# Cross-attention and experts: three row loads issued as 120 and 5 partitions

**Trace summary.** One profiled execution on the slowest core, in us unless ns is written; L12 is line 12 of the kernel. 1 busy time (PEld: TensorE's weight loads), 2 busy tenths in 40 slices (PEclk: granted clock), 3 DMA queues, 4 the chain that ended last, 5 costly groups with the idle time before them and its releaser, 6 DMA issues.

```text
span 199.0 us, 3339 instructions
## 1 busy us (share of the span) xinstructions
PE 194.6 (98%) x1194; PEld 161.0 (81%) x1194; DVE 133.8 (67%) x297; ACT 92.6 (47%) x194; POOL 1.7 (1%) x11
## 2 busy tenths in 40 slices
PE   8999999999999999999999999999999999999993
PEld 7846846546556759999999999999999999999993
DVE  0577352346548687696878867887877878878743
ACT  2315546306306675494545534535436345364440
POOL 3000000000000000000000000000000000000000
PEclk9999999999999999999999999999999999999998
DMA  6999999999999999601888692069189860000003
GB/s 230 380 415 409 403 406 407 408 407 410 404 409 415 407 414 416 263 0 7 27 237 134 173 185 12 3 246 112 8 282 77 27 27 0 0 3 0 0 3 92
DMA packets 11312, 41.09 MB, mean 206 GB/s; under 512 B 1376, under 2 KB 2592, under 8 KB 11296
## 3 DMA queue, kind: packets, MB, share of 16 engines
q1 hardware_dynamic: 11168, 40.76, 66.1%
q10 hardware_dynamic: 128, 0.11, 0.2%
HBM read 39.03 MB, written 0.46 MB: 198 GB/s over the span
## 4 chain that ended last, share of the span: by engine, by line
PE 86%; DMA 8%; SPq 3%; DVE 1%; issue 0%; POOL 0%; POOLq 0%
PE scores L946 30%; PE ptb L984 18%; PE ob L946 8%; DMA rows<-ctx_n 8%; PE scores L1082 8%; PE ob L1059 6%; SPq L298 2%; PE tail L854 2%; PE ptb L846 2%; PE mb L864 1%; PE mb L1045 1%; PE ob L911 1%; PE ptb L875 1%; DVE rows L839 1%; PE mb L911 1%; PE ob L901 1%
## 5 line engine op out<-in xcount | busy, mean ns | idle before, releaser
L490 ACT CAST hhi<-rows 128x448 fp32r<-128x448 f32 (+1 forms) x33 | 18.3, 555 | 49.9 <-DVE rows L771 48.0
L776 DVE TENSOR_TENSOR hlo<-rows,hhi 128x448 fp32r<-128x448 f32 (+1 forms) x33 | 20.1, 611 | 16.5 <-ACT hhi L490 16.2
L946 PE MATMUL scores<-x2hi,whi 128*128 128x448 f32 (+1 forms) x114 | 29.6, 341 | 0.0
L946 PE MATMUL scores<-x2hi,wlo 128*128 128x448 f32 (+1 forms) x114 | 29.3, 338 | 0.0
L946 PE MATMUL scores<-x2lo,whi 128*128 128x448 f32 (+1 forms) x114 | 29.2, 337 | 0.0
L662 DVE TENSOR_TENSOR wlo<-ring,whi 128x768 fp32r<-128x768 f32 x28 | 26.8, 958 | 2.2
L403 ACT CAST whi<-ring 128x768 fp32r<-128x768 f32 x28 | 23.2, 830 | 0.0
L1059 PE MATMUL ob<-rows,probsT 125*56 125x256 f32 x192 | 22.0, 381 | 0.2 <-DMA rows<-ctx_n 0.2
L984 PE MATMUL ptb<-hhi,whi 128*128 128x448 f32 x60 | 21.8, 363 | 0.0
L984 PE MATMUL ptb<-hhi,wlo 128*128 128x448 f32 x60 | 21.7, 362 | 0.0
L984 PE MATMUL ptb<-hlo,whi 128*128 128x448 f32 x60 | 21.6, 360 | 0.0
(11 more groups left out here) (207 smaller groups left out, 256.6 us busy)
## 6 DMA issues: line engine op xcount, KB each, us to landing
rows<-ctx_n SPq DMA_DIRECT2D x24, 512.0 KB, 12.7
ring<-ctx_t SPq DMA_DIRECT2D x24, 500.0 KB, 8.2
ring<-wffn SPq DMA_DIRECT2D x14, 768.0 KB, 12.5
rows<-w32T SPq DMA_DIRECT2D x6, 224.0 KB, 11.2
front<-xw SPq DMA_DIRECT2D x1, 768.0 KB, 4.4
first<-wffn SPq DMA_DIRECT2D x1, 768.0 KB, 15.6
first<-wffn SPq DMA_DIRECT2D x2, 384.0 KB, 15.7
wkv<-wproj SPq DMA_DIRECT2D x1, 512.0 KB, 10.3
```

The source lines that it names most:

```text
L490: act.copy(hhi[u % 2][:, t], hid[u % 2][:, t]).then_inc(hhi_done, 1)
L776: dve.tensor_tensor(hlo[u % 2][:, t], hid[u % 2][:, t], hhi[u % 2][:, t].bitcast(F32), ALU.subtract).then_inc(hlo_done, 1)
L946: ins = mm(dst, w[k], xx[:, k, t], start=n == 0, stop=n == 3 * KD - 1)
```

**Old kernel.**

- time, median of 3 (lowest to highest): 200.63 us (200.60 to 201.04)
- the profiled execution's own time: 200.79 us
- its span: 199.0 us
- TensorE matmul busy: 194.6 us (98%)
- VectorE busy: 133.8 us (67%)
- ScalarE busy: 92.6 us (47%)
- moved by DMA: 41.09 MB
- loads of rows: 24, 512 KB each, median 12.7 us from issue to landing

**Task.**

```python
def attention(x, ctx, wq, wk, wv, wo):          # x: layer-normed
    q, k_new, v_new = x @ wq.T, x @ wk.T, x @ wv.T
    k = concatenate([ctx, k_new], axis=1)       # the context serves as keys
    v = concatenate([ctx, v_new], axis=1)       # and as values
    attn = softmax(q @ k.T / 16, axis=-1)
    return (attn @ v) @ wo.T

def experts(x, router_w, gate_w, up_w, down_w): # x: layer-normed, 448 tokens
    w = top_p_weights(softmax(x @ router_w.T), 0.9)
    out = 0
    for e in range(8):                          # 512 hidden channels each
        out += (silu(x @ gate_w[e].T) * (x @ up_w[e].T)) @ down_w[e].T * w[:, e:e + 1]
    return out

x = x + attention(layernorm(x), ctx_2048, ...)
return x + experts(layernorm(x), ...)
```

**Patch.** Of the 24 loads of rows, the first part of batches 0, 2 and 4 is issued as two transfers, of partitions 0 to 119 and of partitions 120 to 124. Partitions 125 to 127 of these parts are not loaded. The other 21 loads keep 128 partitions. The wait for a part counts the transfers that have gone to its semaphore.

```diff
+MOST = 120
+IN_TWO = ((0, 0), (2, 0), (4, 0))
...
         def rows_arrived(eng, b, part):
-            eng.wait_ge(rows_in[b % NSLOTS][part], 16 * (b // NSLOTS + 1))
+            transfers = sum(1 + ((i, part) in IN_TWO) for i in range(b % NSLOTS, b + 1, NSLOTS))
+            eng.wait_ge(rows_in[b % NSLOTS][part], 16 * transfers)
...
                 c = slice(part * GC * D, (part + 1) * GC * D)
-                sp.dma_start(rows[b % NSLOTS][:, c], ctx_n[b, :, c]).then_inc(rows_in[b % NSLOTS][part], 16)
+                for p in (slice(0, MOST), slice(MOST, CP)) if (b, part) in IN_TWO else (slice(0, P),):
+                    sp.dma_start(rows[b % NSLOTS][p, c], ctx_n[b, p, c]).then_inc(rows_in[b % NSLOTS][part], 16)
```

**Effect.** New time over old: 1.0272, so slower.

The kernel takes 206.31 us (median of 5 runs, 205.87 to 206.50) against 200.87 us before (5 runs): ratio 1.0272, 95% interval 1.026 to 1.0284, 5.4 us slower. The range of the prediction ended at 201.15 us.

A forecast was written before the change was run, and what follows sets the result against it. The prediction took the kernel as bound by TensorE, 194.6 of 199.0 us busy. Its sum was 200.63 - 0.09 = 200.54 us; weighing the slower case too, it forecast 200.65 us, range 200.3 to 201.15 us.

The forecast's parts named there:

- What sets the end: End of the kernel: last rows land at 71.81 us, and everything after 72 us is TensorE back to back.
- Rows hold TensorE up in one place only: Before the last weighted sum at 71.95 us: 0.15 us of idle time, the most the change can give back.
- 36 KB less at 407 GB/s, 0.09 us gained: Stream ahead of the last rows: three transfers lose three partitions of 4 KB each, taking 0.09 us off the idle time.
- The three extra issues: On SyncE, which runs some 16 us ahead of the landing: their cost does not surface.
- The way to the other side: Split transfers: five engines carry one packet more, last rows 0.48 us later, 201.1 us; chance 0.22 for slower by over 0.2%.

**Why the prediction was wrong.**

**The main cause.** Splitting the loads by partitions, as 120 and 5, made packets slower, those of the split loads and those of the transfers around them. A packet of 4,000 or 4,096 bytes usually takes 0.16 us; in the three stretches where the split parts pass, over half of these packets (724 of 1,272) now took more than 0.2 us. The engines stay busy (DMA share 1.02 to 1.03) while the stream falls from 406 to 410 GB/s to 278 to 312 GB/s around each of the three split loads, 5.2 us lost in all, and the kernel takes 206.31 in place of 200.87 us. The packets themselves account for it: the net sum of their time beyond 0.16 us each, for packets started between 12 and 70 us and divided by sixteen engines, is 6.0 us after and 0.6 us before. The same three loads cut by columns, with 128 partitions in each half, kept the rate and the time (ratio 1.001).

That the place of landing can do this was shown by two kernels that loaded the three parts whole and behind each of them four extra transfers of the same eight rows: landing on every fourth partition the stream kept 407 to 412 GB/s (202.05 us), on eight neighbouring ones it fell to 373 to 379 GB/s (203.49 us). For the shapes 120 and 5 themselves landing is the explanation that fits, and it is not shown: their rows may also be read from memory in another order, and no run changed the one without the other for them. The picture behind it is that rows go to other engines than in a transfer of 128 partitions, so that several engines write into one small group of partitions at a time.

The Trainium skill has a rule for each half of this picture. Its page "DMA: Bandwidth & Descriptors", section "Why a DMA increments its semaphore by 16 and not by 1", gives a transfer to the largest number of engines up to sixteen that divides the slowest dimension of both its sides: fifteen for 120 rows, five for 5. The traces do not show which engine moved a packet, so this is not shown here. Its page "SBUF — State Buffer", section "Door 1: The DMA port swizzle", says that an aligned group of four neighbouring partitions, and the four that lie 32 above them, share one DMA port. The pair of loads of eight rows agrees with it (every fourth partition kept its rate, neighbours lost it).

Point by point:

- **What sets the end: right.** The prediction tied the end of the kernel to the landing of the last rows. It is tied to it: from that landing to the end it is 127.2 us before (71.81 to 199.0) and after (77.53 to 204.7), and also in the kernel whose extra loads of eight rows land on every fourth partition (72.71 to 199.9). A delay of the stream passes through in full.
- **Rows hold TensorE up in one place only: true before, not after.** The 0.15 us of idle time there bounds what a faster stream can give. For a slower stream there is no such bound: TensorE then idled 1.85 us before the second pair's scores as well, far ahead of the one wait that the profile before shows.
- **The term that failed: 36 KB less at 407 GB/s, 0.09 us gained.** It priced the split loads, and the transfers around them, at the rate of the whole loads. Around the split loads the stream ran at 278 to 312 GB/s, and 5.4 us were lost. The bytes hardly matter: with all 128 partitions loaded, as 112 and 16, the kernel still took 205.50 us.
- **The three extra issues: right, they cost nothing that counts.** As many transfers, cut by columns with 128 partitions in each, took 201.01 us, ratio 1.001 (1.0 to 1.0019).
- **The way to the other side: right sign, wrong mechanism and size.** It let the 120 rows fall on fifteen engines and the five on five of those, and charged one packet more at 0.16 us each, 0.48 us in all. Uneven load is not needed for the loss, since 112 and 16 divide evenly by sixteen and lost 4.7 us. The five partitions loaded once more behind a whole load cost 1.8 us for three such loads. What was missing is that packets of these loads, and of the loads beside them, run slower.

Three things stay open. Whether landing is the whole reason for the shapes 120 and 5, as said above. The exact price of a collision: by an estimate with engines that share a group's rate evenly, loading each of the three parts as eight transfers of 16 neighbouring partitions was to cost 11.5 us in all, and as eight transfers landing on every eighth partition 3.9 us; single runs lost 5.1 and 8.0 us, with as many slow packets in both (654 and 653), and part of both losses is DMA engines that stood idle. And the split of the 5.4 us: 1.8 us were measured for the small transfers behind whole loads, the rest for the 120 partitions is the difference.

**What to carry to other kernels.**

In a stream that runs at its limit, three empty partitions of 128 were cheaper than the two transfers that drop them: 36 KB less are 0.09 us at the full rate, and the shapes without them cost 5.4 us for three loads. If such a load has to be split, cut it by columns and keep the 128 partitions, which cost nothing here (ratio 1.001). When DMA engines are busy but the GB/s of a stretch fall, look at which partitions the transfers of that stretch land on; and when a change touches a transfer's shape, price it by a row with that shape or leave the price open, since the busy share of the engines tells nothing of it.

**What the runs showed of the hardware that was not expected.**

- Slow transfers come with slow neighbours in the queue: the three split loads have 375 rows, a packet each, and 741 packets took over 0.2 us (10 before), so at least 366 of them belong to other loads.
- Twenty kilobytes on five neighbouring partitions, loaded behind a whole load, cost 0.6 us each time, where the whole stream moves 20 KB in 0.05 us (20 KB at 407 GB/s).
- The "98% busy" of TensorE in the profile before hid how closely it ran with the loads: a loss of 1.2 us in the stream between 17 and 22 us was followed by 1.85 us of idle time at 24 us.
